# A graph network on one core: pairs of subs built behind the tiles of a group's sum

**Profile.** How to read it: one execution, slowest core, us unless ns; L and a number is a source line. 1 busy time by engine, 2 the same in 40 slices (tenths; PEclk the granted TensorE clock), 3 DMA queues, 4 the chain that set the end, 5 groups by cost and what they waited for, 6 DMA issues and landing times. The chain is left out here.

```text
span 7168.6 us, 85301 instructions
## 1 busy us (share of the span) xinstructions
PE 5480.5 (76%) x24053; PEld 3976.9 (55%) x24053; DVE 2241.7 (31%) x6146; ACT 3517.9 (49%) x3014; POOL 4253.9 (59%) x4449
## 2 busy tenths in 40 slices
PE   5577677668867787787787888778887777888887
PEld 3233333356656565665566666556666665666665
DVE  6577777712221222222122222212222221222222
ACT  3355555535544554553455555435555543555554
POOL 1666666656646666665666666466666646666664
PEclk9566666679888988998788898878998987898898
DMA  5544444455565555556555555745555574555554
GB/s 178 181 162 159 156 155 159 159 166 171 173 212 155 167 174 171 172 172 217 148 172 173 173 170 171 221 142 170 173 173 170 174 223 141 163 168 166 163 170 132
DMA packets 812705, 1221.60 MB, mean 170 GB/s; under 512 B 91537, under 2 KB 630418, under 8 KB 806386
## 3 DMA queue, kind: packets, MB, share of 16 engines
q1 hardware_dynamic: 599600, 637.56, 28.9%
q0 software_dynamic: 212496, 580.28, 26.9%
q10 hardware_dynamic: 434, 1.81, 0.1%
HBM read 1039.45 MB, written 179.83 MB: 170 GB/s over the span
## 5 line engine op out<-in xcount | busy, mean ns | idle before, releaser
L732 POOL DMA_INDIRECT messages<-table,src_stage x4407 | 4223.9, 958 | 2805.1 <-issue 1738.6
L923 ACT ACTIVATE counts<-raw 128x2048 fp32r<-128x2048 uint8 x1512 | 2475.1, 1689 | 1388.0 <-remote 906.7
L1712 PE MATMUL four_ps<-counts,parts 128*128 128x512 f32 x10584 | 2805.2, 418 | 456.0 <-ACT counts L923 238.6
L1712 PEld LDWEIGHTS four_ps<-counts,parts 128*128 128x128 f32 x10584 | 2061.1, 198 | 1090.0 <-issue 678.2
L1587 PE MATMUL agg_ps<-selection,messages 128*128 128x136 f32 x8814 | 1304.1, 298 | 647.8 <-issue 540.2
L1587 PEld LDWEIGHTS agg_ps<-selection,messages 128*128 128x128 f32 x8814 | 1274.9, 217 | 713.2 <-issue 576.2
L1223 DVE TENSOR_TENSOR running<-running,agg_ps 128x128 f32<-128x128 f32 x477 | 137.0, 287 | 3952.6 <-PE agg_ps L1587 1995.0
L885 ACT ACTIVATE room<-four_ps 128x784 uint8<-128x784 f32 x768 | 592.5, 821 | 490.2 <-PE four_ps L1658 242.8
L1658 PE MATMUL four_ps<-room 128*128 128x392 bf16 x1536 | 534.0, 479 | 379.7 <-ACT room L885 286.2
L1186 DVE TENSOR_TENSOR selection<-agg_ps,dst_stage 128x1088 fp32r<-128x1088 f32 (+1 forms) x554 | 706.7, 1276 | 7.9 <-issue 0.6
L1306 DVE TENSOR_SCALAR room<-room 128x392 bf16<-128x392 f16 x1536 | 517.3, 337 | 139.5 <-PE four_ps L1658 63.8
(11 more groups left out here) (169 smaller groups left out, 2279.6 us busy)
## 6 DMA issues: line engine op xcount, KB each, us to landing
raw<-adjacency SPq DMA_DIRECT2D x756, 448.0 KB
adjacency<-room SPq DMA_DIRECT2D x48, 1568.0 KB
messages<-table,src_stage POOLq DMA_INDIRECT x4407
parts<-table SPq DMA_DIRECT2D x35, 1792.0 KB, 12.1
table<-table_stage SPq DMA_DIRECT2D x108, 512.0 KB
h_old<-states SPq DMA_DIRECT2D x120, 256.0 KB
states<-h_new SPq DMA_DIRECT2D x108, 256.0 KB
table<-room SPq DMA_DIRECT2D x12, 512.0 KB
```

Of the source, the lines that this page charges most:

```text
L732: nc.gpsimd.indirect_dma_start(messages[:, slot, t, :, :].rearrange("p i f -> p (i f)").bitcast(F32), None, table[k.layer % 2], bass.Indir ...
L923: nc.scalar.activation(to, of, ACT.Copy).then_inc(expanded, 1)
L1712: last = mm(strip_ps, parts[:, block, half, :], counts[:, p % 2, a + at, :], start=(block == 0 and half == 0), stop=(block == BLOCKS - 1 a ...
```

**Old kernel.**

- time, median of 3 runs: 7164.58 us (7164.13 to 7175.65)
- the profiled execution's own time: 7170.35 us
- its span: 7168.6 us
- granted TensorE clock, mean: 0.831
- busy: PE, DVE, ACT, POOL: 76%, 31%, 49%, 59%

**Computes.**

```python
h = relu(x @ enc_w1.T + enc_b1) @ enc_w2.T + enc_b2
def step(h, w):                       # five times, w = conv_w[layer]
    m = h @ w
    agg = segment_sum(m[src], dst, num_segments=n_nodes)
    ir, iz, i_n = split(agg @ gru_wih.T + gru_bih, 3)
    hr, hz, h_n = split(h @ gru_whh.T + gru_bhh, 3)
    r, z = sigmoid(ir + hr), sigmoid(iz + hz)
    n = tanh(i_n + r * h_n)
    return (1 - z) * n + z * h
out = x + sigmoid(relu(relu(h) @ dec_w1.T + dec_b1) @ dec_w2.T + dec_b2)
```

**Change tried.** In `building` TensorE's sum of a group calls a function behind each tile, which builds one pair of subs (pair `s * 8 + t` behind tile `t` of step `s`), and the group's semaphore `summed` is raised at the last matmul of the eighth tile, ahead of the eighth pair. VectorE's add moves behind the fourth set of one-hots, the end of the step. The GRU's parts in the stage move to one step later on VectorE, ScalarE (candidate, table) and TensorE (table). The matmuls, their operands and their number stay.

```diff
 # ScalarE
-                        if has_gru and s == 3:
+                        if has_gru and s == 4:
                             candidate(v, J)
...
-                        if has_gru and s == 4:
+                        if has_gru and s == 5:
                             make_table(v, J, r_ps)
 # VectorE
                         select_next(k, c, s, STEPS)
+                        one_hots(i, STEP_SETS * s + 2)
+                        if not first and s == 3:
+                            before_candidate(v, J, r_ps, z_ps)
+                        if not first and s == 4:
+                            after_candidate(0, v, None, J, h_old[0])
+                        if not first and s == 6:
+                            low_halves(v + CHUNKS, J, r_ps)
+                        one_hots(i, STEP_SETS * s + 3)
                         if first and s == 0:
                             add_second_dense(k, c)
                         else:
                             add(k, c, s, sum_used=None if isinstance(i, int) and i < 2 else v - 1)
-                        one_hots(i, STEP_SETS * s + 2)
-                        if not first and s == 2:
-                            before_candidate(v, J, r_ps, z_ps)
...
-                        one_hots(i, STEP_SETS * s + 3)
 # TensorE, sum_group
                         last = mm(agg_ps[s % 2][:, at:at + TILE_WINDOW], messages[:, slot, t, half, :], selection[:, s % 2, t, :],
                                   start=(t == 0 and half == 0), stop=(t == n_tiles - 1 and half == 1), skip_group_check=True)
+                    if t == n_tiles - 1 and n_tiles == GT:
+                        last.then_inc(summed, 1)
+                    if between:
+                        between(t)
...
-            def build_counts(i, a):
-
-                pe.wait_ge(hot, i * CHUNK_SETS + (a + 1))
-                for t in range(SET):
-                    if t % 2 == 0:
-                        wait(pe, counts_out, i * CHUNK_PAIRS + (a * SET_PAIRS + t // 2 - 1))
+            def build_pair(i, q):
+
+                a, first = divmod(q, SET_PAIRS)
+                if first == 0:
+                    pe.wait_ge(hot, i * CHUNK_SETS + (a + 1))
+                wait(pe, counts_out, i * CHUNK_PAIRS + (q - 1))
+                for t in (2 * first, 2 * first + 1):
                     last = mm(four_banks[:, t, 0:KEYS], low_hot[:, a % 2, t, :], key_hot[:, a % 2, t, :], start=True, stop=True)
-                    if t % 2 == 1:
-                        last.then_inc(built, 1)
+                last.then_inc(built, 1)
 # TensorE, building
-                        sum_group(k, i + DENSE_CHUNKS, s)
+                        def pair_behind(t):
+                            build_pair(i, s * GT + t)
+                        sum_group(k, i + DENSE_CHUNKS, s, pair_behind)
...
-                        for a in range(s * STEP_SETS, (s + 1) * STEP_SETS):
-                            build_counts(i, a)
...
-                        if not first and s == 4:
+                        if not first and s == 5:
                             make_table(0, v, J, r_ps)
```

More of the change, by code:

```diff
@@ L1574, in _, with sum_group @@
                 last.then_inc(keys_turned, 1)
-            def sum_group(k, c, s):
+            def sum_group(k, c, s, between=None):
                 g = c * STEPS + (k.group + s)
@@ L1593, in sum_group @@
                               start=False, stop=True, skip_group_check=True)
-                last.then_inc(summed, 1)
+                    last.then_inc(summed, 1)
             def gates(v, j, a, complete, h, h_ready):
```

**Effect.** Slower: a run takes 1.8% more time than it did.

The changed kernel takes 7293.73 us (7290.59 to 7306.26) against 7170.11 us (four runs of each), 1.0175 times as long, with a 95% interval of 1.0163 to 1.0187. The forecast was 7040 us.

A forecast was written before the change was run, and what follows sets the result against it. It took GpSimd's gathers, 10.0 us a step, plus 1.4 us of VectorE boundary as the bound: 11.4 us in place of 12.7, 96 times, 125 us less. Forecast 7040 us, with 6960 to 7150 us 8 times in 10.

The forecast's parts named there:

- The order of the work bounds it: Building stage: no engine fills the 12.7 us step; ScalarE idles 6.06 us and VectorE 3.64 us around the sum's matmul burst.
- 11.4 us a step: Building step after the change: 10.0 us of eight GpSimd gathers plus 1.4 us of boundary, down from 12.7 us.
- the step's boundary: End of each building step: VectorE's add waits for the last tile and delays the next one-hots, put at 1.4 us.
- The gain from the overlap: Building stage: ScalarE's 6.6 us and VectorE's one-hots run beside the sum, saving 1.3 us a step, 125 us over 96.
- The strongest way to the other side: Building stage: 4.6 us behind TensorE's records is unrecorded low-clock work, so 13.3 us a step, 7220 us; slower given 0.12.
- the clock would hold: TensorE's granted clock in the building stage, 0.63 before, should stay at least as high with an even stream; called doubtful.
- the later stages keep their time: Stages after the building stage, which ends at 1431 us, were expected to take as long as before.

**Why the prediction was wrong.**

The main cause: in the building stage TensorE's completions reach the engines that wait for them late once GpSimd has issued more than about four gathers without a pause, and the change put more of the waiting there. Before, the pairs (two matmuls each, which ScalarE evicts together) were built behind the sum, and the late evictions were mostly the first one behind it. With a pair behind every tile of the sum, evictions are late all through the step, and GpSimd issues 16 gathers in a row 31 times in place of 2. Of 768 evictions 65 started over 1 us late before and 101 after, which makes 175 and 274 us; in the first four gathers of a run it was 1 of 520 and 0 of 227. The building step went from 12.7 to 14.2 us, 96 times, and that is the 123.6 us by which the kernel got slower. How much of the lateness lay on the path was not worked out. But with every second gather left out, the new order took 6976.5 us and the old one 6986.7 us, with 17 and 13 late evictions: the loss is there only with the full run of gathers.

Point by point:

- "The order of the work bounds it." The prediction saw that ScalarE and VectorE idled 6.06 and 3.64 us at the sum of a step and put that down to the sum's matmuls running in one burst, so that pairs between the tiles would fill it. This is the step that failed. ScalarE was still evicting until 816.4 us and the burst's records ended at 817.2 us, so only 0.8 of its 6.06 us lay beside the burst. The add and the eviction then started together at 822.4 us, 1.7 us after GpSimd's last gather of that step. With half of the gathers and the order left as it was, an add started 0.13 us after the sum's records ended. Most of that idle time was a late completion, and pairs between the tiles did not fill it.
- "11.4 us a step." The sum took 10.0 us of GpSimd's gathers as the floor and 1.4 us for the step's boundary on VectorE, and had no term for late completions. It measured 14.2 us. In the changed kernel there are stops of 10 us in which TensorE does nothing and ScalarE next to nothing, while GpSimd issues gathers 1.25 us apart. Late pairs also hold up VectorE: it waited 100.5 us in place of 9.6 for them (from 300 to 1200 us), and TensorE waited for VectorE's one-hots 113 us in place of 33. GpSimd, whose next slots come free with the end of a sum, waited for sums 243 us in place of 184.
- The gain from the overlap was mis-sized too: 1.3 us a step was forecast, but with half of the gathers a step takes 10.87 us in the new order and 10.84 us in the old. Running evictions beside the sum saves waits for evictions (49 us in place of 87 over 900 us), but now TensorE waits for one-hots (204 us in place of 69).
- The strongest way to the other side gave 7220 us and had the direction right, with the wrong reason: it took 4.6 us between the end of TensorE's records and the release at 822.4 us for unrecorded TensorE work at the low clock. But the granted clock was 1.00 there, from 816 to 822 us, which is the higher of its two levels (2.4 GHz). The wait went away when GpSimd gathered less. And in a stop of the changed kernel the completions of two pairs were recorded 0.06 us apart, though one pair's matmuls take 0.50 us: had the work itself been late, they would have been at least that far apart.
- That the clock would hold was right (0.66 after 0.63), and so was that the later stages keep their time: the last eviction comes 126.8 us later and the kernel ends 123.6 us later.
- The later add and the shifted parts of the GRU do nothing: with TensorE's order alone put back the kernel took 7165.2 us, 0.9994 times the time before. Nor do the stores of the counts matter: cut to a hundredth, they left 7289.3 us.

What stays open is by which way the gathers delay TensorE's completions, and whether TensorE's own work is held up for a part of such a stop. Gathers of half of the rows at the same number left 7248.7 us, so the number, or GpSimd's time on it, counts for more than the bytes. Making GpSimd wait for the landing of each group of eight broke up the long stops but gave 7281.5 us, since TensorE then waited for messages; there 1 of 387 evictions was late in the first four gathers of a run and 95 of 291 in the last four. So the place in the unbroken run matters, but a pause after every four gathers was not tried, and why the changed order makes the runs longer is not known.

**What to carry to other kernels.**

Before filling an idle gap by a finer interleaving, ask what ended it, and compare the recorded end of the work waited for with the start of the engine that waited. Here two engines that wait for different things started 0.04 us apart, 5 us after the work had ended and behind a third engine's run of DMA issues, and a new order of the work did not fill that gap. A finer interleaving spreads handoffs over the step, and those that fall late in such a run pay its delay. To price such a gap, take away half of the suspected traffic in both orders and compare; to find what it hangs on, count the late handoffs by what the suspected engine was doing.

**What the runs showed of the hardware.**

While GpSimd issued indirect gathers 1.25 us apart, evictions and adds that waited for TensorE started up to 10 us after the records of the matmuls they needed, and then two in a row (860.07 us, two evictions). In the first four gathers of a run none of the changed kernel's evictions was late by over 1 us (0 of 227), in the fifth to eighth 45 of 227, from the ninth on 51 of 86. With four gathers a step in place of eight, an add followed its sum by 0.13 us. That GpSimd's issuing, and not its bytes alone, is felt by engines that wait for TensorE was not expected: half of the gathers were worth 317 us in the changed kernel, half of the bytes 45 us.
